# A decoder layer on one core: TensorE's waits per PSUM bank, and four instruction lists put together anew

## The chip, the cores and the metric

The program runs on one core of one Trainium2 chip. TensorE multiplies and writes PSUM (8 banks of 512 fp32 columns), VectorE and ScalarE read PSUM and do the elementwise work, GpSimd works in SBUF only, and the sync engine issues the transfers. The metric is the time of one execution in microseconds of device time, the median of the runs. The profile is of one execution, with its own time.

## The reference

For each of 8 batches of 256 tokens of width 256:

```python
x = x + mamba2(layernorm(x))            # in_proj 1288 columns, 4-tap convolution + silu, softplus(dt),
                                        # scan over 8 heads of 64 with state 128, gate, rms norm, out_proj
x = x + xattn(layernorm(x), ctx)        # 12 heads of 64, q and k layer-normed over 768, softmax, Wo + bo
x = x + ffn(layernorm(x))               # act_quant(x) @ weight_quant(W_gate/up).T, relu(g)**2 * u,
                                        # act_quant(h) @ weight_quant(W_down).T, inner width 1024
```

The scan is computed as products over two chunks of 128 tokens with decay matrices. `act_quant` scales a row by 127 / max|x| and rounds it, `weight_quant` rounds weights to -1, 0, 1 times their mean size. The sizes that matter: tokens as two tiles of 128 rows, 768 query/key/value columns, 1024 hidden columns.

## The kernel before

All weights are loaded once. A batch goes through three stages: the mixer (steps with m), the attention (k for keys and values, q for queries, h for heads, o for its output) and the feed-forward (f). Each engine has a dictionary of steps, and a list of names that it works through in order; an engine stops at a step until the semaphores that the step names have their counts. So the four lists are the schedule. `FIRST` is the list for batch 0, `ORDER` is one turn and is run for i = 1 to 7, `LAST` is what remains, with the batch written out. In a turn the mixer is at batch i, keys, values and queries at i - 1, the output of the attention and the feed-forward at i - 2 (`LAGS`; a further "-1" in an item takes one more). So three batches are in flight, and one turn holds one feed-forward, one attention, one mixer.

The step names on TensorE: m3 transposes the normalised x (line 583), m5 and mx0 to mx5 are the dt and convolution columns of the input projection (635, 625), m9a/m9b the gate columns (643), m12 and m13 small products, m13d and m14 the differences for the decay (660), m15a/b transposes of the inputs (682), m18a/b the mixing products (692), m19 the product across the chunks (701), m21a/b transposes of the gated result (708), m23a/b the output product (719). k3 transposes the context, k5/k5b is the key projection, k11/k11b the value projection (600), k9 and q9 the wide transposes of normalised keys and queries (592), q3 transposes the normalised x, q5/q5b is the query projection (600). hs0 to hs5 are scores of head pairs (782), ht0 to ht11 transposes of the probabilities (795), hw0 to hw5 the weighing of values (809), hr and hb the row sums (817, 824), o2a/b the output (834). f3 transposes the rounded input, f50 to f53 are gate and up products (858), f11a/b transposes of the rounded hidden values (870), f13a/b the down product (880).

On VectorE hx0 to hx5 are the maxima (1398), f50 to f53 the products relu squared times up (1471), f6/f7 the hidden maxima and scales (1478), f10a/b the rounding (1499), f12a/b the copy of the transposed values (1505), f14 the output (1514), m24 and o3 the two residual sums (1339, 1425), q6/q7 the query statistics (1165). On ScalarE he0 to he11 are the exponentials (1055), hc0 to hc11 the copies of transposed probabilities (1065), hg the copies of the weighed values (1073), f50 to f53 relu and square (1082), f9a/b the hidden scaling (1090). GpSimd does inverse roots, the decay steps (515), xsum (510), xw (528), the skip products (535) and xres (550).

PSUM: A0 to A3 serve the mixer, the values and the feed-forward in turn, C0 to C3 keys, queries and attention. Since a bank is used by several stages, the first step of a stage waits until the stage before has read all its banks. For example, line 620 ff.:

```python
            def m3(b):
                pe.wait_ge(*at(xn_ready, b, NT))
                pe.wait_ge(*at(v_ready, b))
                if not (isinstance(b, int) and b < 2):
                    pe.wait_ge(*at(out_ready, b - 1))
```

`at(event, b, n)` is the semaphore with the count of b finished batches plus n. m3 writes A0 alone, but waits for the whole output of the batch two before, whose product lies in A3.

Of the kernel before, what the change touches and what calls it, by code (L numbers as in the profile page):

```python
# [18 lines left out]
BF16 = mybir.dt.bfloat16  # L19
# [3 lines left out]
P = 128  # L23
# [43 lines left out]
def decoder_layer(nc, x, ctx_in, cols_in, rows_in, in_proj_t, out_proj_t, wq_in, wk_in, wv_in, wo_in,  # L67
                  w_gate_t, w_up_t, w_down_t, out):
    ctx = ExitStack()
    with ctx:  # L70
# [111 lines left out]
        raw_up = qbuf[:, :]  # L182
# [36 lines left out]
        hq = sb("hq", [P, NT, FF], BF16)  # L219
        hqT = sb("hqT", [P, NF, TOKENS], BF16)  # L220
# [7 lines left out]
        def e(name, count=1):  # L228
# [143 lines left out]
                   "m15b hs4 ht7 hw2 m18a ht8 hs5").split(),  # L372
# [3 lines left out]
                    "md3 hc7 he8 he9 hc8 hc9 he10").split(),  # L376
# [11 lines left out]
            "pe": ("m3 m5 k3 mx0 mx1 mx2 mx3 k5 mx4 mx5 k5b m9a m12 m9b m13d m15a m15b m13 m14 m18a k9 w3 m19 m18b "  # L388
                   "m21a m21b m23a m23b k11 q3 q5 q5b q9 k11b").split(),
            "act": ("m4 k4 ma0 ma1 ma2 m7 mh0 ma3 mh1 w0 ma4 ma5 mh2 w1 w2 m10a m10b mh3 m13 mh4 md0 mh5 md1 k7 "  # L390
                    "m16a m16b md2 md3 k8 m22a m21a m21b k10 k10c m22b q4 k12a w7 w8 w9 q7 q8 q10 k12b").split(),
            "dve": ("m0 k0 m2 k2 m6 m7 m8 k6 m10 mi0 m11 k7 mi1 mi2 m11a m11b k8 mi3 mi4 mi5 m14 m17a m15 m16 m19a "
                    "m17b w3 m20a m20b m19b m20c k10 m20d m22 w4 m24 q0 q2 w5 w6 q6 q7 q8 q10 q10c").split(),
            "pool": ("m1 k1 k6 m11 k7 m12 m18a m3 m18 m18b m22 q2 q1 q6 q7").split(),
# [1162 lines left out]
```

## Time and profile before

| | |
|---|---|
| median of 3 runs | 725.41 us (724.64 to 728.18) |
| the profiled execution | 725.12 us, its span 723.1 us |
| TensorE busy | 631.1 us (87%), mean granted clock 0.976 |
| TensorE weight loads busy | 422.6 us (58%) |
| VectorE busy | 513.5 us (71%) |
| ScalarE busy | 409.0 us (57%) |
| GpSimd busy | 137.9 us (19%) |

The page divides the span into 40 slices and gives each engine's share in tenths. The chain that ended last spends 55% of the span on TensorE, 15% on VectorE and 5% each on ScalarE and GpSimd; 18% of it is time in which the profile shows no wait. Rows of a timeline merge consecutive instructions of one kind; a matmul on fp32 appears as two. A row of the windows gives the window, its length, the busy us (and instructions) of TensorE, of its weight loads, VectorE, ScalarE and GpSimd, then the granted clock, the DMA share and GB/s. A bracket at a row's end tells how long the engine was idle ahead of it and what released it.

### The profile page before, as it was taken

What the parts mean: (1) busy time and instruction counts of PE and PEld (TensorE: products, weight loads), DVE (VectorE), ACT (ScalarE), POOL (GpSimd) and SP (SyncE); (2) the same over time, 40 slices, a digit from 0 to 9 for tenths busy, and PEclk for the clock granted to TensorE, in tenths of its full rate; (3) what the DMA queues carried; (4) which work ended last, traced back from release to release, by engine and by line L of the source; (5) the groups of instructions that cost most, each with busy time, mean ns of one, the idle gap of its engine ahead of it and who ended that gap; (6) DMA issues with size and microseconds to landing.
All of it is one profiled execution on the core that took longest, in us unless ns stands there. A gap on an engine that the chain in (4) does not pass through costs nothing.

```text
span 723.1 us, 10233 instructions
## 1 busy us (share of the span) xinstructions
PE 631.1 (87%) x3458; PEld 422.6 (58%) x3466; DVE 513.5 (71%) x1325; ACT 409.0 (57%) x1003; POOL 137.9 (19%) x142
## 2 busy tenths in 40 slices
PE   2967899979998899979999899989999899976755
PEld 2554657746675656746675566746675566744442
DVE  2876587679857887688847887688857796663445
ACT  1744486267736486266846487276845486265703
POOL 1241032101501024200501023400512022200000
PEclk9989999999999999999999999999999999998986
DMA  8400000000000001000000000000000000000000
GB/s 323 166 30 0 1 1 30 0 7 10 30 2 0 15 2 30 0 1 16 1 30 0 15 1 1 29 1 16 1 30 0 16 1 1 1 0 1 0 15 15
DMA packets 10851, 15.25 MB, mean 21 GB/s; under 512 B 688, under 2 KB 9264, under 8 KB 10800
## 3 DMA queue, kind: packets, MB, share of 16 engines
q1 hardware_dynamic: 10800, 14.61, 5.8%
q8 instruction: 28, 0.46, 0.2%
q14 instruction: 23, 0.19, 0.1%
HBM read 12.51 MB, written 2.10 MB: 20 GB/s over the span
## 4 chain that ended last, share of the span: by engine, by line
PE 55%; issue 18%; DVE 15%; ACT 5%; POOL 5%; DMA 1%; SPq 0%; POOLq 0%; DVEq 0%; ACTq 0%
PE bank L600 10%; PE bank L834 5%; PE bank L809 5%; PE bank L782 4%; PE bank L719 4%; PE bank L795 4%; PE bank L692 3%; PE bank L643 3%; PE bank L660 2%; PE bank L625 2%; DVE conv L1234 2%; PE bank L592 2%; PE bank L858 2%; PE bank L583 2%; POOL steps L515 2%
## 5 line engine op out<-in xcount | busy, mean ns | idle before, releaser
L1055 ACT ACTIVATE pbuf<-bank,negmax 128x256 f32<-128x256 f32 x192 | 89.2, 477 | 18.4 <-DVE negmax L1398 15.9
L1398 DVE TENSOR_REDUCE negmax<-bank 128x4 f32<-128x1024 f32 x48 | 58.7, 1223 | 35.8 <-PE bank L782 35.8
L1065 ACT ACTIVATE pbuf<-bank 128x512 f32<-128x512 f32 x96 | 58.0, 604 | 33.9 <-PE bank L795 33.8
L1234 DVE SCALAR_TENSOR_TENSOR conv<-bank,cols,conv 128x255 f32<-128x255 f32 (+1 forms) x144 | 64.2, 470 | 3.8 <-ACT conv L924 3.6
L795 PE MATMUL bank<-ident,pbuf 128*128 128x128 f32 x384 | 60.9, 281 | 6.7 <-ACT pbuf L1065 3.8
L795 PEld LDWEIGHTS bank<-ident,pbuf 128*128 128x128 f32 x384 | 43.5, 143 | 34.4 <-issue 28.1
L994 ACT ACTIVATE kn<-bank,k_shift,k_rstd 128x512 f32<-128x512 f32 x16 | 12.5, 779 | 87.3 <-DVE k_shift L1176 87.3
L782 PE MATMUL bank<-kT,qT 64*128 64x256 f32 x384 | 55.1, 406 | 3.2 <-ACT pbuf L1055 3.0
L515 POOL TENSOR_TENSOR steps<-upto,dta 128x1024 f32<-128x1024 f32 x16 | 32.8, 2064 | 130.2 <-DVE dta L1222 130.2
L809 PE MATMUL bank<-pbuf,vals 128*64 128x256 f32 x384 | 50.3, 390 | 0.0
L625 PE MATMUL bank<-xnT,w_in 128*128 128x256 f32 x192 | 48.5, 397 | 0.8
L782 PEld LDWEIGHTS bank<-kT,qT 64*128 64x128 f32 x384 | 33.3, 187 | 22.4 <-issue 10.3
L600 PE MATMUL bank<-w_q,xhT 128*128 128x512 f32 (+1 forms) x128 | 44.0, 489 | 1.2 <-issue 1.2
L600 PE MATMUL bank<-w_v,cT 128*128 128x512 f32 (+1 forms) x128 | 43.5, 492 | 1.1 <-DVE x L1339 1.1
L834 PE MATMUL bank<-w_o,oT 128*128 128x256 f32 x192 | 42.8, 379 | 0.2 <-DVE oT L1416 0.2
L600 PE MATMUL bank<-w_k,cT 128*128 128x512 f32 (+1 forms) x128 | 42.8, 486 | 0.0
L625 PEld LDWEIGHTS bank<-xnT,w_in 128*128 128x128 f32 x192 | 35.7, 195 | 9.0 <-DVE conv L1234 2.5
L1055 ACT ACTIVATION_READ_ACCUMULATOR pbuf<-bank,negmax 128x1 f32 x192 | 40.0, 208 | 0.0
L834 PEld LDWEIGHTS bank<-w_o,oT 128*128 128x128 f32 x192 | 36.3, 190 | 5.3 <-issue 0.5
L924 ACT ACTIVATE conv<-bank,cols 128x256 f32<-128x256 f32 x48 | 26.7, 575 | 22.0 <-PE bank L625 22.0
L600 PEld LDWEIGHTS bank<-w_v,cT 128*128 128x128 f32 x128 | 24.5, 193 | 18.8 <-issue 17.2
L600 PEld LDWEIGHTS bank<-w_q,xhT 128*128 128x128 f32 x128 | 23.8, 190 | 18.6 <-issue 16.7
(208 smaller groups left out, 1341.6 us busy)
## 6 DMA issues: line engine op xcount, KB each, us to landing
x_sb<-in_x SPq DMA_DIRECT2D x8, 256.0 KB, 2.7
c_sb<-in_ctx SPq DMA_DIRECT2D x8, 256.0 KB, 3.0
out<-y_out SPq DMA_DIRECT2D x8, 256.0 KB, 2.2
w_in<-in_in_proj_t SPq DMA_DIRECT2D x1, 1288.0 KB, 7.0
pbuf<-in_w_gate_t SPq DMA_DIRECT2D x1, 1024.0 KB, 14.1
qbuf<-in_w_up_t SPq DMA_DIRECT2D x1, 1024.0 KB, 13.6
hid<-in_w_down_t SPq DMA_DIRECT2D x1, 1024.0 KB, 14.4
w_k<-in_wk SPq DMA_DIRECT2D x1, 768.0 KB, 8.7
```

The costliest lines, as they stand in the source:

```text
L515: pool.tensor_tensor(steps[:, c, :, :], upto[:, None, :].to_broadcast([P, HEADS, P]), dta[:, c, :, None].to_broadcast([P, HEADS, P]), ALU. ...
L600: last = pe.matmul(bank[:, 0:n1 - n0], xT[:, k, t * P:(t + 1) * P], w[:, k, n0:n1], start=(k == 0), stop=(k == ND - 1))
L625: last = pe.matmul(bank[:, 0:TOKENS], w_in[:, k, INNER + m * P:INNER + (m + 1) * P], xnT[:, k, :], start=(k == 0), stop=(k == ND - 1))
L719: last = pe.matmul(A3[:, t * DIM:(t + 1) * DIM], ygT[:, k, t * P:(t + 1) * P], w_out[:, k, :], start=(k == 0), stop=(k == NI - 1))
L782: last = pe.matmul((C0, C1)[i][:, t * TOKENS:(t + 1) * TOKENS], qT[p0:p0 + QDIM, p, t * P:(t + 1) * P], kT[p0:p0 + QDIM, p, :], start=True ...
L795: last = pe.transpose(C2[:, j * TOKENS + t * P:j * TOKENS + (t + 1) * P], prob[:, n % 2, t, j * P:(j + 1) * P], ident[:, :])
L809: last = pe.matmul(C3[QDIM * i:QDIM * (i + 1), c0:c0 + TOKENS], vals[:, j, QDIM * h:QDIM * (h + 1)], probT[:, h % 4, j, :], start=(j == 0) ...
L834: last = pe.matmul(C3[:, t * DIM:(t + 1) * DIM], oT[:, k, t * P:(t + 1) * P], w_o[:, k, :], start=(k == 0), stop=(k == NQ - 1))
L1055: last = act.activation(prob[:, n % 2, t, :], (C0, C1)[n % 2][:, t * TOKENS:(t + 1) * TOKENS], ACT.Exp, bias=negmax[:, n, t:t + 1], accum_ ...
L1065: act.activation(probT[:, n % 4, :, :], C2[:, :].rearrange("p (j t) -> p j t", j=NT), ACT.Copy).then_inc(probT_ready[0], 1)
L1234: dve.scalar_tensor_tensor(conv[:, m, back:TOKENS], (A2, A3, A0, A1, A2, A3)[m][:, 0:TOKENS - back], col("conv_w", m * TAPS + k), conv[:, ...
L1398: dve.tensor_reduce(negmax[:, 2 * p:2 * p + 2, :], C01[:, :, :].rearrange("p h (t j) -> p h t j", t=NT), op=ALU.max, axis=AX.X, negate=Tru ...
```

## The change

1. Waits of TensorE steps are split by the bank that the step writes: m3 waits for the hidden products (last read of A0), m5 for the first transposed hidden copy (A1), mx0 for both (A2), mx1 for the output (A3); likewise k3, k5, k11/k11b, q5/q5b, the scores, ht0, hw0, f3 and f50.
2. hq and hqT, the rounded hidden values and their transpose, move into a buffer shared with the raw up weights, which had been under the queries; a wait of ScalarE's q7 in the first batch goes.
3. All lists (FIRST, ORDER, LAST; four engines) are written anew. Where a turn is cut changes too: before it begins with ht9 of the batch in the heads, now with hs3.

```diff
-        raw_up = qbuf[:, :]
...
-        hq = sb("hq", [P, NT, FF], BF16)
-        hqT = sb("hqT", [P, NF, TOKENS], BF16)
+        hbuf = sb("hbuf", [P, ND * FF])
+        raw_up = hbuf[:, :]
+        hq = hbuf[:, 0:FF].bitcast(BF16).rearrange("p (t n) -> p t n", t=NT)
+        hqT = hbuf[:, FF:2 * FF].bitcast(BF16).rearrange("p (k t) -> p k t", k=NF)
...
-            "pe": ("ht9-1 hw3-1 m18b-1 ht10-1 m19-1 k3 ht11-1 hw4-1 hw5-1 hr-1 m21a-1 m21b-1 hb-1 m23a-1 m23b-1 o2a "
-                   "o2b k5 k5b k11 k11b k9 f3 q3 f50 f51 f52 f53 q5 f11a q5b f11b f13a f13b m3 q9 m5 mx0 hs0 mx1 "
...
+                   "m19-1 ht10-1 m18b-1 ht11-1 hw4-1 hw5-1 hr-1 m21a-1 k3 hb-1 m21b-1 m23a-1 o2a o2b k5 m23b-1 k5b "
+                   "k11 k11b f3 k9 f50 f51 q3 f52 f53 q5 m3 q5b f11a f11b m5 f13a mx0 f13b q9 hs0 mx1 mx2 mx3 ht0 "
...
             def m3(b):
...
-                if not (isinstance(b, int) and b < 2):
-                    pe.wait_ge(*at(out_ready, b - 1))
+                if b >= 2:
+                    pe.wait_ge(*at(hid_ready, b - 1))
...
             def xbc(m):
                 def step(b):
+                    if m < 2 and b >= 2:
+                        pe.wait_ge(*(at(hqT_ready, b - 1), at(out_ready, b - 1))[m])
...
             def m5(b):
...
+                if b >= 2:
+                    pe.wait_ge(*at(hqT_ready, b - 2, 1))
...
             def k3(b):
-                pe.wait_ge(*at(prob_ready, b))
+                if b >= 1:
+                    pe.wait_ge(*at(prob_ready, b - 1, QHEADS - 1))
...
             def k5(b):
-                pe.wait_ge(*at(oT_ready, b))
+                if b >= 1:
+                    pe.wait_ge(*at(oT_ready, b - 1, 2))
...
             def k11(b):
-                pe.wait_ge(*at(x1_ready, b, NT))
+                pe.wait_ge(*at(cT_ready, b, ND))
+                pe.wait_ge(*at(yoff_read, b, 1))
+                pe.wait_ge(*at(ygT_ready, b, 1))
                 project((A0, A1), cT, w_v, 0, v_psum)
             def k11b(b):
+                pe.wait_ge(*at(x1_ready, b, NT))
                 project((A2, A3), cT, w_v, 1, v_psum)
...
             def q5(b):
-                pe.wait_ge(*at(kT_by_act, b, 4))
+                pe.wait_ge(*at(kT_by_act, b, 2))
...
             def q5b(b):
+                pe.wait_ge(*at(kT_by_act, b, 4))
...
             def scores(p):
-                    if p == 0:
-                        pe.wait_ge(*at(qT_by_act, b, 2))
-                        pe.wait_ge(*at(qT_by_dve, b, 4))
-                    else:
+                    pe.wait_ge(*(at(qT_by_dve, b, 2), at(qT_by_act, b, 2), at(qT_by_dve, b, 4))[p // 2])
+                    if p >= 1:
                         pe.wait_ge(*at(prob_ready, b, 2 * p))
...
             def f3(b):
-                pe.wait_ge(*at(v_ready, b + 1 if isinstance(b, int) and b == BATCH - 1 else b + 2))
+                if b < BATCH - 1:
+                    pe.wait_ge(*at(v_ready, b + 1, 1))
+                else:
+                    pe.wait_ge(*at(v_ready, b + 1))
...
             def gate_up(u):
                     if u == 0:
+                        if b < BATCH - 1:
+                            pe.wait_ge(*at(v_ready, b + 2))
...
             def q7(b):
-                if isinstance(b, int) and b == 0:
-                    act.wait_ge(s_wq, 2)
```

What the lists issue, at three places. Line numbers of the two kernels differ (870 and 897 are both the transposes of rounded hidden values, 880 and 907 the down product, 858 and 885 gate and up).

TensorE in the first turn that holds a feed-forward, from the query projection on (xhT, xn: normalised x for the queries and for the next mixer; hq, hqT: hidden values; qbuf: normalised queries), before:

```order
L600 MATMUL bank<-w_q,xhT 128x512 x2
L600 MATMUL bank<-w_q,xhT 128x256 x2
L870 MATMUL bank<-identb,hq 128x128 x8
L600 MATMUL bank<-w_q,xhT 128x512 x2
L600 MATMUL bank<-w_q,xhT 128x256 x2
L870 MATMUL bank<-identb,hq 128x128 x8
L880 MATMUL bank<-q_down,hqT 128x256 x16
L583 MATMUL bank<-ident,xn 128x128 x4
L592 MATMUL bank<-ident,qbuf 128x128 x12
L635 MATMUL bank<-w_in,xnT 128x8 x4
L625 MATMUL bank<-xnT,w_in 128x256 x2
```

and now (hbuf: hidden values):

```order
L610 MATMUL bank<-w_q,xhT 128x512 x2
L610 MATMUL bank<-w_q,xhT 128x256 x2
L593 MATMUL bank<-ident,xn 128x128 x4
L610 MATMUL bank<-w_q,xhT 128x512 x2
L610 MATMUL bank<-w_q,xhT 128x256 x2
L897 MATMUL bank<-identb,hbuf 128x128 x16
L649 MATMUL bank<-w_in,xnT 128x8 x4
L907 MATMUL bank<-q_down,hbuf 128x256 x8
L637 MATMUL bank<-xnT,w_in 128x256 x2
L907 MATMUL bank<-q_down,hbuf 128x256 x8
L602 MATMUL bank<-ident,qbuf 128x128 x12
L800 MATMUL bank<-kT,qT 128x256 x4
```

The transposes of xn, the dt columns and the first convolution product now stand among the hidden transposes and the down products, and the query transposes behind both halves of the down product.

TensorE in the last pass, from the last batch's query path to its first scores (kn, xh: keys and x normalised; fq: rounded input of the feed-forward), before:

```order
L858 MATMUL bank<-q_gate,fqT 128x512 x2
L858 MATMUL bank<-q_up,fqT 128x512 x2
L858 MATMUL bank<-q_gate,fqT 128x512 x2
L858 MATMUL bank<-q_up,fqT 128x512 x2
L600 MATMUL bank<-w_q,xhT 128x512 x2
L600 MATMUL bank<-w_q,xhT 128x256 x2
L600 MATMUL bank<-w_q,xhT 128x512 x2
L600 MATMUL bank<-w_q,xhT 128x256 x2
L592 MATMUL bank<-ident,qbuf 128x128 x12
L858 MATMUL bank<-q_gate,fqT 128x512 x2
L858 MATMUL bank<-q_up,fqT 128x512 x2
L782 MATMUL bank<-kT,qT 128x256 x4
```

and now:

```order
L593 MATMUL bank<-ident,xh 128x128 x4
L602 MATMUL bank<-ident,kn 128x128 x12
L610 MATMUL bank<-w_q,xhT 128x512 x2
L610 MATMUL bank<-w_q,xhT 128x256 x2
L610 MATMUL bank<-w_q,xhT 128x512 x2
L610 MATMUL bank<-w_q,xhT 128x256 x2
L610 MATMUL bank<-w_v,cT 128x512 x2
L610 MATMUL bank<-w_v,cT 128x256 x2
L602 MATMUL bank<-ident,qbuf 128x128 x12
L593 MATMUL bank<-identb,fq 128x128 x4
L800 MATMUL bank<-kT,qT 128x256 x4
L885 MATMUL bank<-q_gate,fqT 128x512 x2
```

The gate and up products, which stood between the key transposes and the query projection, have gone behind the first scores (kT, qT); the second half of the value projection has come between the projections and the query transposes.

GpSimd in the first pass (steps: input of the decay; xt: skip product; xw: chunk input; k_rstd, y_rstd: inverse roots), before:

```order
L502 TENSOR_TENSOR k_rstd<-k_var,minus_half 128x1
L515 TENSOR_TENSOR steps<-upto,dta 128x1024
L502 TENSOR_TENSOR k_rstd<-k_var,minus_half 128x1
L515 TENSOR_TENSOR steps<-upto,dta 128x1024
L535 TENSOR_TENSOR xt<-xt,rows 128x512
L510 TENSOR_TENSOR xsum<-x_sb,xn 128x512
L528 TENSOR_TENSOR xw<-xdt,edge 128x512
L535 TENSOR_TENSOR xt<-xt,rows 128x512
```

and now:

```order
L525 TENSOR_TENSOR steps<-upto,dta 128x1024
L512 TENSOR_TENSOR k_rstd<-k_var,minus_half 128x1
L520 TENSOR_TENSOR xsum<-x_sb,xn 128x512
L525 TENSOR_TENSOR steps<-upto,dta 128x1024
L512 TENSOR_TENSOR k_rstd<-k_var,minus_half 128x1
L538 TENSOR_TENSOR xw<-xdt,edge 128x512
L545 TENSOR_TENSOR xt<-xt,rows 128x512 x2
```

xsum stands ahead of the second decay step, and xw ahead of both skip products.

## Rows read from the trace of the kernel before

**Rows 1.** The page's slices: granted clock of TensorE in tenths of full speed, 40 slices.
```profile
PEclk9989999999999999999999999999999999998986
```

**Rows 2.** Windows: the first pass, one steady turn, the end; busy us by engine.
```profile
0.00:78.00 78.00, 51.95 (x204) 35.23 (x205) 49.27 (x138) 35.43 (x60) 19.03 (x29) 0.93 0.33 120
324.00:406.00 82.00, 76.72 (x436) 51.66 (x434) 62.87 (x166) 49.60 (x125) 15.00 (x15) 1.00 0.03 11
650.00:723.00 73.00, 46.35 (x274) 29.26 (x275) 34.01 (x69) 31.62 (x82) 0.70 (x1) 0.83 0.02 8
```

**Rows 3.** TensorE's waits, 370 to 452 us (total us, times, longest us).
```profile
PE bank L870 <- DVE hq L1499: 1.8, 2, 1.1
PE bank L858 <- DVE hid L1471: 1.5, 2, 1.2
PE bank L583 <- DVE y_out L1514: 1.1, 1, 1.1
PE bank L880 <- DVE hqT L1505: 0.5, 1, 0.5
PE bank L858 <- DVE fqT L1464: 0.3, 1, 0.3
```

**Rows 4.** Timeline of TensorE in two turns (start us, us, line, operation, shapes, count).
```profile
370.30 3.72 PE L719 MATMUL bank<-w_out,ygT 128*128 128x256 f32 x16
...
379.04 5.32 PE L600 MATMUL bank<-w_k,cT 128*128 128x512 f32 x16
...
389.36 1.47 PE L592 MATMUL bank<-ident,kn 128*128 128x128 f32 x12
...
391.80 0.38 PE L858 MATMUL bank<-q_gate,fqT 128*128 128x512 bf16 x1 [0.30 <-DVE fqT L1464]
...
412.40 1.13 PE L782 MATMUL bank<-kT,qT 64*128 64x256 f32 x8
...
494.35 1.13 PE L782 MATMUL bank<-kT,qT 64*128 64x256 f32 x8
```

**Rows 5.** Timeline of VectorE in the feed-forward stretch.
```profile
389.36 0.43 DVE L1450 TENSOR_SCALAR fq<-fn 128x512 bf16<-128x512 f32 x1
...
393.94 0.69 DVE L1471 TENSOR_TENSOR hid<-relu,bank 128x512 f32<-128x512 f32 x1 [1.52 <-ACT relu L1084]
...
395.27 0.68 DVE L1471 TENSOR_TENSOR hid<-relu,bank 128x512 f32<-128x512 f32 x1
...
403.88 0.68 DVE L1499 TENSOR_SCALAR hq<-hid 128x1024 bf16<-128x1024 f32 x1
```

**Rows 6.** Timeline of TensorE in the last pass.
```profile
625.38 5.32 PE L600 MATMUL bank<-w_k,cT 128*128 128x512 f32 x16
...
650.86 2.82 PE L592 MATMUL bank<-ident,qbuf 128*128 128x128 f32 x12 [3.64 <-ACT qbuf L995]
...
654.87 1.13 PE L782 MATMUL bank<-kT,qT 64*128 64x256 f32 x8 [0.16 <-DVE qT L1382]
...
663.74 1.74 PE L782 MATMUL bank<-kT,qT 64*128 64x256 f32 x8 [2.10 <-ACT pbuf L1055]
...
686.06 0.31 PE L817 MATMUL bank<-ident,rinv 128*96 128x128 f32 x1
```

**Rows 7.** Timelines of GpSimd, VectorE and TensorE in the first pass.
```profile
39.35 1.96 POOL L535 TENSOR_TENSOR xt<-xt,rows 128x512 f32<-128x512 f32 x1 [4.56 <-DVE xdt L1293]
41.27 2.26 POOL L510 TENSOR_TENSOR xsum<-x_sb,xn 128x512 f32<-128x512 f32 x1
43.49 1.49 POOL L528 TENSOR_TENSOR xw<-xdt,edge 128x512 f32<-128x512 f32 x1
...
43.12 0.96 DVE L1293 TENSOR_TENSOR xdt<-xt,dt 128x512 f32<-128x512 f32 x1
...
45.99 1.89 PE L692 MATMUL bank<-xdt,decay 128*128 128x64 f32 x16
```

**Rows 8.** Windows: two microseconds of the last pass.
```profile
664.00:666.00 2.00, 2.00 (x11) 1.25 (x10) 0.46 (x1) 0.17 (x1) 0.00 (x0) 0.53 0.00 0
```

More of the change, by code:

```diff
@@ L368, in decoder_layer @@
         ORDER = {
[3 rows of a table removed]
-                   "m15b hs4 ht7 hw2 m18a ht8 hs5").split(),
[3 rows of a table removed]
-                    "md3 hc7 he8 he9 hc8 hc9 he10").split(),
[3 rows of a table removed]
-                    "m10 m11 mi1 hx2 m11a mi2 m11b mi3").split(),
-            "pool": ("m1-4 k7-4 q6-4 q7-4 m11-4 m12-4 m18a-4 m18-4 m3-4 q2-4 k1-4 m18b-4 m22-4 f1-3 k6-3 q1-3").split(),
[3 rows of a table added]
+                   "mx4 mx5 hs1 ht1 m9a m9b ht2 hs2 ht3 m12 hw0 hw1 ht4 m13d").split(),
[4 rows of a table added]
+                    "f52 f53 k10c f9a f9b m4 q7 q8").split(),
[3 rows of a table added]
+                    "f52 f53 f7 f10a q6 f10b f12a q7 f12b q8 q10 m6 f14 hx0 m7").split(),
@@ L382, in decoder_layer @@
+            "pool": ("m18b-11 q7-17 k7-13 m12-12 m18-18 q6-16 m18a-13 q2-12 q1-15 m3-7 k6-10 f1-9 m11-7 k1-17 "
+                     "m22-11 m1-6").split(),
         }
-        LAGS = {"m": 0, "k": 1, "k0": 0, "k1": 0, "k2": 0, "q": 1, "h": 1, "o": 2, "f": 2}
+        LAGS = {"m": 0, "k": 1, "k0": 0, "k1": 0, "k2": 0, "q": 1, "h": 1, "o": 2, "f": 2, "w": 1}
         MOST = 2
         FIRST = {
[L388 to L394, printed above, removed]
+            "pe": ("m3 m5 mx0 mx1 mx2 k3 mx3 mx4 mx5 k5 m9a m9b m12 k5b m13d m15a m13 m14 m15b w3 m19 m18a m18b "
+                   "m21a m21b k9 m23a m23b k11 q3 q5 q5b q9 k11b").split(),
+            "act": ("m4 ma0 ma1 ma2 k4 ma3 mh0 m7 mh1 ma4 ma5 w0 mh2 mh3 w1 m10a m13 mh4 m10b mh5 w2 md0 m16a k7 "
+                    "md1 k8 md2 m16b md3 m21a m21b m22a k10 m22b q4 k10c w7 w8 w9 q7 q8 q10 k12a k12b").split(),
+            "dve": ("m0 m2 k0 m6 k2 m7 m8 mi0 mi1 m10 mi2 m11 mi3 m11a k6 mi4 mi5 m11b k7 m17a k8 m14 m15 w3 m17b "
+                    "m16 m19a m20a m20b m19b m20c m20d m22 w4 m24 q0 k10 q2 w5 w6 q6 q7 q8 q10 q10c").split(),
+            "pool": ("m1 k1 m11 k6 m3 m12 k7 m18 m18a m18b m22 q2 q1 q6 q7").split(),
@@ L395, in decoder_layer @@
         }
         LAST = {
[4 rows of a table removed]
-                   "o2a@7 o2b@7 f3@7 f50@7 f51@7 f52@7 f53@7 f11a@7 f11b@7 f13a@7 f13b@7").split(),
[3 rows of a table removed]
-                    "f9b@6 hc9@7 he10@7 he11@7 hc10@7 hg1@7 hc11@7 hg2@7 f50@7 f51@7 f52@7 f53@7 f9a@7 f9b@7").split(),
[4 rows of a table removed]
-                    "f0@7 f2@7 f4@7 f2s@7 f50@7 f51@7 f6@7 f52@7 f53@7 f7@7 f10a@7 f10b@7 f12a@7 f12b@7 f14@7").split(),
[4 rows of a table removed]
-                     "f1@7").split(),
[5 rows of a table added]
+                   "f50@7 f51@7 f52@7 f53@7 f11a@7 f13a@7 f11b@7 f13b@7").split(),
[6 rows of a table added]
+                    "f9b@6 hc9@7 he10@7 he11@7 hc10@7 hc11@7 hg2@7 f50@7 f51@7 f52@7 f53@7 f9a@7 f9b@7").split(),
[5 rows of a table added]
+                    "f2s@7 f50@7 f51@7 f6@7 f52@7 f53@7 f10a@7 f7@7 f12a@7 f10b@7 f12b@7 f14@7").split(),
[6 rows of a table added]
+                     "m18a@7 m18b@7 m22@7 q2@7 q1@7 f1@6 k6@7 k7@7 q6@7 q7@7 f1@7").split(),
@@ L424, in turn @@
                     b = i - LAGS.get(name, LAGS[name[0]]) - int(more or 0)
-                    if isinstance(b, int) and (b < 0 or b >= BATCH or b == 0 and name in first):
+                    if b < 0 or b >= BATCH or b == 0 and name in first or b > 0 and name[0] == "w":
                         continue
@@ L802, in step @@
                     pe.wait_ge(*at(probT_ready, b, 2 * p + 2))
+                    if p == 0:
+                        pe.wait_ge(*at(qT_by_dve, b, 4))
                     if p >= 2:
```

4 lines of the change are left out of this document (3 added, 1 removed), and 52 rows, old and new, of tables (LAST, ORDER).

## The prediction

> **What bounds the kernel now.** I read the page's slices first: TensorE's granted clock is full except near both ends [rows 1]. The windows tell three regimes apart: in a steady turn TensorE works 76.7 of 82 us, in the first pass 52 of 78, in the last 73 us only 46 [rows 2]. Of 5.3 us idle per steady turn no single wait is long. The waits of one turn sum to 5.2 us (1.8, 1.5, 1.1, 0.5, 0.3), and all of them stand in the feed-forward stretch, for VectorE's results: hidden values, their rounding, the transposed hidden copy, the output [rows 3]. So the chain relu, square, product, maximum, scale, round, transpose bounds that stretch, TensorE's own work bounds the rest of a turn, and latency bounds both ends.
>
> The places I compute with: T, where the key projection begins (379.04), and S, where the next batch's first scores begin (412.40). S recurs at 494.35, so a turn lasts 82 us [rows 4]. T to S is 33.4 us: 5.2 of the waits above, about 1.0 of pipeline drain (seven restarts of some 0.15, the difference between a group's start-to-start time and its row's length; an estimate), and 27.2 of work. S to T is 48.6 us and has practically no wait.
>
> **The steady turn.** No matmul, activation or vector operation goes. TensorE is given other work for its gaps. After T come the key projection, now with the second half of the mixer's output product among it, the value projection, the transposes of the rounded input (f3, moved ahead of the key transposes), k9, two gate/up steps, q3, the other two, q5, m3, q5b, f11a, f11b, m5, f13a, mx0, f13b, q9, S. New to the stretch is only m23b, half of a row of 3.72 us [rows 4], 1.8 us; it leaves the S to T part. I walked this list with the old durations and the chains of the other engines:
> - f3 needs the rounded input. Before, it was ready at 389.8, 10.75 us after T [rows 5]. The second key half now comes 1.8 later and its statistics stand ahead of the rounding, so 12.6. TensorE arrives at 10.3 + 1.8 = 12.1. Wait 0.45.
> - The third gate/up step needs the first product. From the first gate matmul to that product's end is 391.80 to 394.63, 2.8 us [rows 4, 5]. Two steps and q3 cover 2.1. Wait 0.7.
> - The fourth needs the second product, 1.3 us after the first (394.63 to 395.95, [rows 5]), one step of 0.86 covers part. Wait 0.35.
> - f11b needs the second rounded half, which came 8.6 us after the second product (395.95 to 404.57, [rows 5]), 0.6 of it for a transposed copy that now stands behind it: 8.0. From the second product on TensorE has the fourth step, q5, m3, q5b and f11a, 0.9 + 2.6 + 0.5 + 2.6 + 0.4 = 7.0 us. Wait 1.0.
> - m5 waits for the first transposed copy 0.15, mx0 for the second 0.4, S for the query copy 0.3.
>
> The sum of waits is 3.35, and T to S becomes 27.2 + 1.8 + 3.4 = 32.4. Minus the 1.8 that S to T loses, the stretch shrinks from 33.4 to 30.6: **2.8 us per turn**. The split waits on banks are what allows it: m3 used to wait for the whole output (1.1 us, [rows 3]) and now only for the hidden products; m5, mx0 and mx1 wait each for their own bank.
>
> S to T costs 0 in my sum. Its list is permuted within the same work (m9a and m9b together, hw0 and hw1 together, m15a ahead). I followed each score step back over the exponentials and the maximum: the slack left is 0.2 to 0.5 us in four of the five, so it holds but is thin. Its bounds are 0.4 gained (the small waits of before) and 1.5 lost. Behind a late exponential stand the transpose, the weighing and everything after it, because each queue is in order.
>
> S to S contains the feed-forward stretch six times at this price (turns 2 to 7): 6 x 2.8 = 16.8, taken as **17**; bounds 5 and 22, the latter if waits were 2.5.
>
> **The last pass.** Before, from the last key projection (625.38) to the last batch's first scores (654.87) is 29.5 us, with a wait of 3.64 us ahead of the query transposes [rows 6]. Here the feed-forward of the batch before stands between the projections, before and behind. Now all of it but f3 goes behind the scores, and the second value half goes between q5b and q9. The work in the stretch is k5 and k5b 5.2, k11 2.6, q3 0.4, k9 1.3, q5 and q5b 5.2, k11b 2.6, q9 1.3, f3 0.2: 18.8 us. Waits: q3 for the normalised keys 1.0, q5 for the scaled copies 0.9, q9 for the normalised queries 1.1, S 0.1; sum 21.9. That is 7.6 less. What moved must fit under the scores, where the stretch to the row sums took 31.2 us (654.87 to 686.06, [rows 6]). It brings 2.6 us to TensorE and three relu/square pairs to ScalarE, of 1.3 us each (the first two products stand 1.33 apart, [rows 5]); ScalarE works only 31.6 of the last 73 us [rows 2]. Free at best, 3.8 at worst; I take 0, as there is idle time between exponentials. At the very end, the first half's down projection no longer waits for the second half's rounding, some 0.4. Total **8**, bounds 3 and 11.
>
> **The first pass.** GpSimd's queue is in order. At 39.35 it did the skip product (1.96), then xsum (2.26), then xw (1.49), for which TensorE waited until 45.0 [rows 7]. Now xsum stands earlier, in a hole, and xw ahead of the skip product. xw could be done 4.2 us sooner. What follows is then bound by the second scaled input instead: that was ready at 44.1, and the mixing product that needs it started late, in the group of 45.99 to 47.7, only behind xw's product and the first half; that gives near 2.8 (its own 1.0 after 44.1 ends at 45.1, against 47.9). I take **3**, bounds 0 (the later chain over the folded weights holds it) and 6 (earlier convolutions: the six products are no longer split by the keys' transposes).
>
> **Costed at nothing.** hq and hqT share a buffer with the raw up weights, the queries another; the size stays. The wait that goes from ScalarE's q7 in the first batch stood behind all three ternary conversions in ScalarE's own queue, and still does, so nothing is freed. "w" in the table of lags skips nothing, since the repeated lists have no w. The loads of x and c are issued from the sync queue behind xsum and the normalised context; both remain a half turn ahead of their readers.
>
> **Sum.** The profiled execution took 725.1 us (span 723.1 and 2.0 around it), against a median of 725.4. 725.1 - 17 - 8 - 3 = **697 us**.
>
> **Rivals.**
> - *The waits move, half the gain.* VectorE works in order and is busy 62.9 of 82 us [rows 2], more densely in the stretch. xn, the key scaling and the size products now stand ahead of the first hidden product, and any of them late makes everything behind late. Against it: they have their inputs early. Each turn then gains 1.1, the last pass 5, the first 2: 725.1 - 6.6 - 5 - 2 = 711.5.
> - *The clock falls in the last scores.* After a wait of 2.10 us, eight score matmuls took 1.74 us instead of 1.13, and after 3.64 twelve transposes took 2.82 [rows 6], instead of 1.47 in a turn [rows 4], with a granted clock of 0.53 around the former [rows 8]: that is the lower of the two levels, 1.2 GHz. The moved matmuls should fill such holes; if they fall between them the six score steps stretch by 1.3 each: 697 + 8 = 705.
> - *Slower: the score rhythm.* In S to T each of six score steps waits for the exponentials, with 0.2 to 0.5 us of slack. If ScalarE's new order (m10a ahead of he3, mh4 and mh5 ahead of hc4, three md among the copies) made each late by 1 us net, 6 turns lose 36 us and the time is 697 + 36 = 733. It decides from 28/36, 0.8 us per step. For it: the order is tight. Against it: the same work and sequence of needs as before, where these waits came to nearly nothing in a turn [rows 3].
> - *Nothing changes.* The chain of the feed-forward simply takes its length whatever is put in its gaps: 725. Against it: TensorE must do the filler anyway, and it now has less left to do after the chain.
>
> The Trainium skill (TensorE: Matmul & The Clock Gate, section "What's actually happening") says that the throttled clock is the default and activity releases it. By it, the shorter wait ahead of the last query transposes would leave them at full clock, 1.3 us less (2.82 against 1.47), a time of 696; the traces here show that fall after a long wait, and no wait in a steady turn that caused one. It leaves my sum as it is.
>
> **Numbers.** Forecast 0.57, its own range 690 to 705; half the gain 0.22; clock 0.10; nothing 0.05; rhythm 0.06. The first three are faster: 0.89. Within 0.5% (what a measurement here can tell from no change) 0.05, slower 0.06. The range 687 to 714 holds the first three with their bounds and leaves out the last two and the tails.
>
> **What would show it.** S to S near 79.2 instead of 82, with TensorE idle near 2.5 per turn; the waits for the hidden products, rounding and output of 5.2 turned to about 3.4, none for the output. The last key projection to the last first scores near 22. xw done near 41. I am wrong if waits for the exponentials or the transposed copies sum to more than 1 us in a turn, or if VectorE's first hidden product comes more than 3.5 us after the first gate matmul.

## The result and the profile after

| | before | after |
|---|---|---|
| median (4 runs each, taken together) | 725.28 us | 694.62 us (693.48 to 695.04) |
| ratio, 95% interval | | 0.9562 (0.9541 to 0.9584) |
| profiled execution, its span | 725.12, 723.1 us | 695.04, 693.0 us |

The forecast of 697 us is 2.4 us off. That is closer than its terms deserve: the steady turns gave what was forecast, by two errors that cancel (below), the first pass gave more than twice its term, and the last pass less than its term. The last two errors have opposite signs.

Three windows of the kernel after, to be read against [rows 2] (columns as there):

```profile
0.00:70.00 70.00, 51.61 (x208) 36.14 (x208) 47.63 (x140) 35.31 (x60) 18.70 (x30) 0.95 0.37 134
230.00:309.00 79.00, 76.36 (x436) 51.99 (x435) 59.94 (x164) 49.11 (x125) 17.32 (x16) 1.00 0.04 11
620.00:693.00 73.00, 48.20 (x297) 29.28 (x295) 38.42 (x85) 36.71 (x91) 1.24 (x2) 0.88 0.02 8
```

In a turn TensorE works 76.4 us (76.7 before), but in 79 instead of 82: 2.6 us are idle, 5.3 were. In the end stretch it works 48.2 of 73 us, hardly more than the 46 of before.

TensorE's waits in one turn after (234.4 to 313.3; total us, times, longest us), against [rows 3]:

```profile
PE bank L897 <- DVE hbuf L1524: 0.9, 1, 0.9
PE bank L885 <- DVE hid L1496: 0.8, 1, 0.8
PE bank L593 <- DVE fq L1475: 0.3, 1, 0.3
PE bank L800 <- DVE qT L1407: 0.2, 1, 0.2
```

They sum to 2.2 us where 5.2 stood; the wait for the output and that for the transposed hidden copy are gone. The places T (start of the key projection) and S (start of the next batch's first scores) of the prediction in TensorE's timeline after, against [rows 4]:

```profile
155.48 1.13 PE L800 MATMUL bank<-kT,qT 64*128 64x256 f32 x8 [0.22 <-DVE qT L1407]
...
201.99 2.74 PE L610 MATMUL bank<-w_k,cT 128*128 128x512 f32 x8
...
214.51 0.40 PE L593 MATMUL bank<-identb,fq 128*128 128x128 bf16 x4 [0.32 <-DVE fq L1475]
...
216.06 0.59 PE L885 MATMUL bank<-q_gate,fqT 128*128 128x512 bf16 x2
...
219.16 0.60 PE L885 MATMUL bank<-q_gate,fqT 128*128 128x512 bf16 x2 [0.77 <-DVE hid L1496]
...
228.25 0.62 PE L897 MATMUL bank<-identb,hbuf 128*128 128x128 bf16 x8 [0.86 <-DVE hbuf L1524]
...
234.41 1.13 PE L800 MATMUL bank<-kT,qT 64*128 64x256 f32 x8 [0.22 <-DVE qT L1407]
...
313.37 1.13 PE L800 MATMUL bank<-kT,qT 64*128 64x256 f32 x8 [0.21 <-DVE qT L1407]
```

S to S is 78.93 us (155.48 to 234.41), S to T 46.51, T to S 32.42. Four of the six turns are like this one; such a turn, without extra time, is called clean below. The first of the six took 79.87 and the fourth 80.4; in both the granted clock had fallen for a while (0.50 in 75:77, 0.79 in 386:394).

By place, the two timelines account for all 30.1 us of the spans:

| stretch | before | after | gained | forecast |
|---|---|---|---|---|
| start to the first batch's first scores | 83.45 | 75.61 | 7.8 | 3 |
| six turns, S to S | 492.68 | 476.00 | 16.7 | 17 |
| S of batch 7 to the last S | 78.74 | 72.62 | 6.1 | |
| last S to the end | 68.23 | 68.77 | -0.5 | |
| the last two together | | | 5.6 | 8 |

### The profile page after: what moved, and what is told of

It is laid out like the page before. It is cut to its first block, busy times and chain, and to the rows that moved or that the text cites. A ratio compares the mean times of both kernels' runs of the same rounds, so it can differ in the third digit from the quotient of the medians.

```text
span 693.0 us, 10301 instructions
## 1 busy us (share of the span) xinstructions
PE 628.7 (91%) x3466; PEld 424.4 (61%) x3466; DVE 503.2 (73%) x1325; ACT 406.4 (59%) x1003; POOL 140.0 (20%) x142
## 4 chain that ended last, share of the span: by engine, by line
PE 66%; DVE 19%; issue 9%; ACT 4%; POOL 2%; DMA 1%; SPq 0%; DVEq 0%; POOLq 0%; ACTq 0%
PE bank L800 7%; PE bank L610 6%; PE bank L831 6%; PE bank L815 6%; PE bank L856 5%; PE bank L637 5%; PE bank L657 4%; PE bank L733 4%; PE bank L674 4%; PE bank L706 4%; DVE hmax L1503 2%; PE bank L602 2%; PE bank L907 2%; DVE conv L1259 2%; DVE hid L1496 2%
## 5 line engine op out<-in xcount | busy, mean ns | idle before, releaser
L525 POOL TENSOR_TENSOR steps<-upto,dta 128x1024 f32<-128x1024 f32 x16 | 30.7, 1932 | 134.3 <-DVE dta L1247 134.3
L637 PE MATMUL bank<-xnT,w_in 128*128 128x256 f32 x192 | 51.0, 411 | 1.1 <-DVE conv L1259 0.2
L831 PE MATMUL bank<-pbuf,vals 128*64 128x256 f32 x384 | 48.9, 388 | 0.6 <-ACT oT L1098 0.4
L545 POOL TENSOR_TENSOR xt<-xt,rows 128x512 f32<-128x512 f32 x16 | 29.2, 1828 | 29.2 <-DVE xdt L1318 29.2
```

The lines of the kernel that those rows point to most:

```text
L525: pool.tensor_tensor(steps[:, c, :, :], upto[:, None, :].to_broadcast([P, HEADS, P]), dta[:, c, :, None].to_broadcast([P, HEADS, P]), ALU. ...
L545: pool.tensor_tensor(xd[:, c, :].rearrange("p (h d) -> p h d", h=HEADS), xt[:, c, :].rearrange("p (h d) -> p h d", h=HEADS), rows[:, ROW[" ...
L637: last = pe.matmul(bank[:, 0:TOKENS], w_in[:, k, INNER + m * P:INNER + (m + 1) * P], xnT[:, k, :], start=(k == 0), stop=(k == ND - 1))
L831: last = pe.matmul(C3[QDIM * i:QDIM * (i + 1), c0:c0 + TOKENS], vals[:, j, QDIM * h:QDIM * (h + 1)], probT[:, h % 4, j, :], start=(j == 0) ...
```

## The experiments

Twelve kernels ran, each timed beside the kernel before. First, the change was cut in two.

**Waits alone.** All lists from the kernel before, waits and buffers from the changed one:

```diff
# in short, the lists themselves are left out
-        ORDER, FIRST, LAST = lists of the changed kernel
+        ORDER, FIRST, LAST = lists of the kernel before
```

> The changed kernel's waits and buffers with all four lists (first, repeated, last) of the kernel before: the waits alone. Theory: almost every wait is inferred where the old order puts the step, only the transposes of the next batch's normalised input (m3) no longer stand for the output, 1.1 us a turn; with what is late next behind it some 0.8 of it is gained six times, 720 us, ratio 0.993. Rival (the waits are worth nothing without the lists): 725, ratio 1.000. Rival (the waits carry the gain and the lists little): under 710.

723.0 us, ratio 0.9953 (0.9936 to 0.9970), so neither of the two rivals holds. The theory's mechanism shows in the trace: in one turn of it these waits are listed, and none for the output:

```profile
PE bank L890 <- DVE hbuf L1517: 1.8, 2, 1.1
PE bank L878 <- DVE hid L1489: 1.5, 2, 1.2
PE bank L900 <- DVE hbuf L1523: 0.5, 1, 0.5
```

T to S is 32.33 us instead of 33.36, six times 1.0. Some of that is lost in the first pass, where the first scores came 3.9 us later than before: the key projection already began 1.0 us later, the query projections took 6.79 us instead of 5.40, and the value projection behind them 1 us more, with a granted clock of 0.61 in 64:68 and 0.50 in 78:80 (before, 1.00 in both). So the waits alone are worth 1 us a turn with the old order.

**Five waits wide again.** This is the changed kernel with five of its waits as they were.

```diff
-                pe.wait_ge(*at(prob_ready, b - 1, QHEADS - 1))      # k3
+                pe.wait_ge(*at(prob_ready, b))
-                pe.wait_ge(*at(oT_ready, b - 1, 2))                 # k5
+                pe.wait_ge(*at(oT_ready, b))
-                pe.wait_ge(*at(yoff_read, b, 1))                    # k11, and ygT_ready
+                pe.wait_ge(*at(x1_ready, b, NT))
-                pe.wait_ge(*at(kT_by_act, b, 2))                    # q5
+                pe.wait_ge(*at(kT_by_act, b, 4))
-                    pe.wait_ge(*at(v_ready, b + 1, 1))              # f3
+                    pe.wait_ge(*at(v_ready, b + 2))
```

> The changed kernel with five of its narrowed waits made wide again (k3 for all exponentials, k5 for all attention copies, k11 for both halves of the mixer's result, q5 for all four key copies, f3 for both value halves); those that the new order needs stay narrow (m3, m5, mx0, mx1, the score steps). Theory: none of the five is the last to be met where it stands, so 694.6 us, within 1. Rival (each costs a few tenths in a turn): 697 to 700.

721.9 us, ratio 0.9934 (0.9906 to 0.9963): my theory fell, 27 us off. With the new order, most of the gain hangs on these waits. Its ten executions spread from 715.8 to 725.1 us, with a mean granted clock of 0.98 at the short end and 0.97 at the long one, so some of the 27 us is the clock's. The trace is of one of 716.0; in it the clean turn is 81.8 us, 2.8 more than in the changed kernel. TensorE's waits in one turn of it:

```profile
PE bank L610 <- ACT kT L1034: 2.6, 1, 2.6
PE bank L593 <- ACT vals L1054: 1.1, 1, 1.1
PE bank L881 <- DVE hid L1492: 0.8, 1, 0.8
```

ScalarE's new list puts its last key copy (k10c) behind the four relu pairs. q5, asked to wait for four copies instead of two, stands until those are through. The next run took q5's wait by itself.

```diff
-                pe.wait_ge(*at(kT_by_act, b, 2))                    # q5
+                pe.wait_ge(*at(kT_by_act, b, 4))
```

> The changed kernel with one wait made wide again: the first query projection (q5) stands for all four key copies of ScalarE instead of two. With five waits wide the time was 721.9, and a turn showed 2.6 us of waiting at q5, 1.1 at f3 for the second value half, and the eight matmuls behind q5's wait took 4.44 us. Theory (q5 alone carries it: wait 2.6, 1.8 of slower matmuls, and f11b's 0.9 vanishes, 3.5 a turn; f3's 1.1 a turn stands apart): 694.6 + 6 x 3.5 = 715 us. Rival (ScalarE's copies come at a fixed time after the key projection, so without f3's wait q5's only gets longer): 722. Rival (f3's wait was the one that mattered): 701.

714.35 us, ratio 0.9823 (0.9800 to 0.9846): by the medians q5's wait carries 20 of the 27 us, and the other four 8, of which only f3's shows in a turn. In clean turns, which are free of the clock, it is 2.1 us a turn for q5 (81.05 instead of 78.93) and 0.7 for the other four (81.8 instead of 81.05). The number is the first theory's, but its per-turn sum was put together wrongly: I had read the slower matmuls in one turn of the run with five wide waits (4.44 us) and charged them to each, while its other five have 2.82. In this run T to S is 34.55 us in four of the six turns, 2.1 over the changed kernel, and 36.2 in the other two. The difference is in TensorE's timeline, with the windows behind the wait:

```profile
228.23 2.82 PE L610 MATMUL bank<-w_q,xhT 128*128 128x512 f32 x8 [2.56 <-ACT kT L1038]
...
309.31 4.38 PE L610 MATMUL bank<-w_q,xhT 128*128 128x512 f32 x8 [2.56 <-ACT kT L1038]
...
309.00:311.00 2.00, 1.70 (x2) 0.84 (x3) 1.85 (x6) 1.15 (x3) 0.00 (x0) 0.51 0.00 0
...
228.00:230.00 2.00, 1.77 (x4) 0.87 (x5) 1.90 (x6) 1.15 (x2) 0.00 (x0) 1.00 0.00 0
```

The same 2.56 us of waiting, in the same place of the program, cost nothing more in one turn and 1.6 us more in the next. After it the granted clock was 1.00 once (2.4 GHz) and 0.51 once (1.2 GHz).

**The filler.** The next kernel put the three steps of the next batch back behind the feed-forward block.

```diff
-q5 m3 q5b f11a f11b m5 f13a mx0 f13b q9 hs0
+q5 q5b f11a f11b f13a f13b m3 q9 m5 mx0 hs0
```

> The changed kernel, but in the repeated list of TensorE the three steps of the next batch (m3, m5, mx0) stand behind both down projections again (f11a f11b f13a f13b m3 q9 m5 mx0). Theory (work in the gaps is the gain): f11b's wait grows to 1.5 us, f13a and f13b wait 0.5 and 0.7 for the transposed copies, so a turn is about 1.0 longer, 6 x 1.0: 700.6 us. Rival (the gain comes from the order on VectorE and the split waits, the filler does nothing): 694.6.

732.3 us, ratio 1.0078 (1.0055 to 1.0101), slower than the kernel before. Neither theory allowed that. The trace showed q9 waiting 2.9 us a turn for ScalarE's normalised queries: ScalarE does the copy of m3's transposes (m4) ahead of them, and m4 now came late. It was a fault of the experiment, and an example of one list that no longer fits another. With m4 moved along on ScalarE:

```diff
-f9a f9b m4 q7 q8
+f9a f9b q7 q8 m4
```

> The changed kernel with the three steps of the next batch (m3, m5, mx0) behind both down projections on TensorE (f11a f11b f13a f13b m3 q9 m5 mx0), and on ScalarE the copy of m3's transposes (m4) behind the two query normalisations (q7, q8). In the run where m4 stayed ahead of them, q9 waited 2.9 us a turn for ScalarE and the time was 732.3. Theory (work in the gaps is the gain): q9's wait goes, what stays are longer waits at f11b (1.3) and f13a or f13b (0.9), so a turn is 1.1 to 1.5 over the changed kernel: 701 to 704 us. Rival (filler is worth nothing): 694.6. Rival (q9 still waits, the cause of 732 was not m4): 732.

700.1 us, ratio 0.9631 (0.9614 to 0.9649); T to S 33.61 instead of 32.42. So the late m4 was the cause of q9's wait, which is gone. The two longest of TensorE's waits in one turn of it:

```profile
PE bank L897 <- DVE hbuf L1524: 1.3, 1, 1.3
PE bank L907 <- DVE hbuf L1530: 0.9, 1, 0.9
```

Both are as expected: m3 covered part of f11b's wait, and mx0 all of f13b's. These three steps are worth 1.1 us in a clean turn (80.07 instead of 78.93).

The other piece of filler was m23b:

```diff
-m23a-1 o2a o2b k5 m23b-1 k5b
+m23a-1 m23b-1 o2a o2b k5 k5b
```

> The changed kernel with the second half of the mixer's output product (m23b, 1.8 us) back in front of the output projection (o2a) in the repeated list, out of the feed-forward stretch. In the forecast it was the one piece of work that is new to the stretch. Theory A (it only shifts: the rounded input comes 1.8 us sooner with it, so f3's wait of 0.3 stays; the stretch is 1.8 shorter and the other part 1.8 longer): 694.6. Theory B (it fills a gap of the stretch, 0.5 to 1.0 us a turn): 698 to 701.

702.05 us, ratio 0.9659 (0.9630 to 0.9688): it fills. S to T grew by 1.65 us, but T to S shrank by 0.8 only, since f3 now waited 1.23 us instead of 0.32. The rounding of the input began 11.2 us after T instead of 12.0, so only 0.8 of the 1.65 us was given back. That is 0.85 a turn, 5.1 of the 7.4 us between the medians. In the trace the rest lies in two turns of 82.9 and 81.2 us, in which the granted clock fell (0.71 in 154:158, 0.83 in 470:480).

**The first pass.** This is the kernel before with the four FIRST lists of the changed one.

> The kernel before with the changed kernel's four lists for the first batch, nothing else. Theory: the first pass is worth by itself what the traces show at the first scores of the second batch, 7.8 us: 717.5, ratio 0.989. Rival (my forecast for it): 3 us, 722.3. Rival (it is given back in the second turn, which was built for the old end of the first list): 725.

Ratio 0.9900 (0.9864 to 0.9936), which is 7.3 us; the medians are only 4.9 apart, and its five executions spread from 716.1 to 721.4. The profiled one is the longest. It has the first scores 6.2 us sooner and the six turns behind as before, so nothing is given back there, and 6.2 is more than the 3 of my forecast: both rivals fall. It then loses 2.4 us in the last pass, with a granted clock of 0.50 in 645:650, around the last batch's first scores. Two of the edits were then tried alone.

```diff
-            "dve": ("m0 k0 m2 k2 ...
+            "dve": ("m0 m2 k0 k2 ...
```

> The kernel before with one step moved: in VectorE's first list the normalised input (m2) ahead of the context's statistics (k0), as the changed kernel has it. In the changed kernel the first normalised input comes 2.9 us sooner. Theory (a plain shift of the whole first pass): 725.4 - 2.9 = 722.5. Rival (the first pass is bound later, by the folded weights or GpSimd's queue, and takes it back): 725.4.

Ratio 0.9958 (0.9936 to 0.9981), 3.0 us with an interval from 1.4 to 4.6. The context's statistics had kept VectorE standing 3.33 us for a transfer while x was there. The trace has the normalised input 3.5 us sooner, but the first scores only 1.8, so part of the 3.5 is taken back on the way.

```diff
-            "pool": ("m1 k1 k6 m11 k7 m12 m18a m3 m18 m18b ...
+            "pool": ("m1 k1 m11 k6 m3 m12 k7 m18 m18a m18b ...
```

> The kernel before with the changed kernel's first list on GpSimd alone (xsum ahead, the scaled cross input ahead of the skip product). Theory (what my forecast took for the first pass: the product of the scaled cross input no longer waits, then the second scaled input bounds): 725.4 - 3 = 722.4. Rival (all of the 7.8 us that the two traces show there): 717.6. Rival (nothing without the other engines' lists): 725.4.

Ratio 1.0075 (1.0052 to 1.0098), 5.4 us slower, which no theory had. The rows, from GpSimd and VectorE:

```profile
31.19 1.90 POOL L515 TENSOR_TENSOR steps<-upto,dta 128x1024 f32<-128x1024 f32 x1 [18.37 <-DVE dta L1222]
33.05 0.56 POOL L502 TENSOR_TENSOR k_rstd<-k_var,minus_half 128x1 f32<-128x1 f32 x1
...
33.64 1.22 DVE L1176 SCALAR_TENSOR_TENSOR k_shift<-k_mv,k_rstd 128x1 f32<-128x1 f32 x1 [2.52 <-POOL k_rstd L502]
```

The key's inverse root now stands behind the step product, VectorE's old list wants it early, and TensorE waits 4.45 us for the gate behind it, 0.85 before. The four products behind that wait took 3.75 us instead of 1.96, so part of the loss is the clock's. In this pair of orders GpSimd's list loses 5.4 us; among the four new lists it stands in a first pass that gains.

**The ends, improved.** The profile after named two places: the last feed-forward block, and the first pass, where q9 waited 3.64 us and m3 waited 1.46 for the input.

```diff
# in short: the moved items of the lists
 FIRST pe    -q5 q5b q9 k11b      +q5 q5b k11b q9
 FIRST act   -q7 q8 q10 k12a k12b +q7 q8 k12a k12b q10
 FIRST dve   -q8 q10 q10c         +q8
 LAST dve    -f10a@7 f7@7 f12a@7 f10b@7  +f7@7 f10a@7 f10b@7 f12a@7
 LAST pe     -f11a@7 f13a@7 f11b@7 f13b@7 +f11a@7 f11b@7 f13a@7 f13b@7
```

> The changed kernel with its ends reordered, the steady turns untouched. First pass: TensorE's second value projection (k11b) ahead of the query transposes (q9), ScalarE's value copies ahead of its query copy, and VectorE's query copies behind the next batch's statistics and normalised input, as in the other turns. There q9 waited 3.6 us and the next input's transposes (m3) waited for xn at 71.6. Theory: xn is ready near 66.4, the first scores come at 70 to 71 instead of 75.6, 5 us. Last pass: VectorE's second maximum (f7) ahead of the first rounding, both roundings ahead of the copies, both transposes ahead of the down projections, as the kernel before had it. Theory: from the first gate matmul to the store 17.1 us instead of 18.6, 1.5 us. Together 688 us. Rival for the first pass (q9 is bound by the normalised queries at 64.7 in any case, and the first scores only follow it): 2 us. Rival for the end (the old tail was shorter for another reason, such as its clock): 0 us.

688.5 us, ratio 0.9474 (0.9448 to 0.9500). TensorE in its first pass:

```profile
64.52 1.53 PE L602 MATMUL bank<-ident,qbuf 128*128 128x128 f32 x12 [1.07 <-ACT qbuf L1022]
66.22 0.66 PE L593 MATMUL bank<-ident,xn 128*128 128x128 f32 x4 [0.18 <-DVE xn L1183]
...
69.58 1.13 PE L800 MATMUL bank<-kT,qT 64*128 64x256 f32 x8
```

The first scores come 6.0 us sooner than in the changed kernel, and the next turn is 1.0 shorter: its first eight score matmuls took 1.13 us, where the changed kernel, with a granted clock of 0.50 in 75:77, has 2.08. The tail gave 0.9, not 1.5: its last S to the end is 67.8 us instead of 68.8.

**The clock at the end.**

```diff
+            def warm(n):
+                def step(b):
+                    for _ in range(n):
+                        pe.matmul(C0[:, 0:BANK], identb[:, :], q_gate[:, 0, 0:BANK], start=True, stop=True)
+                return step
+ LAST pe: 24 ahead of f3@7, 2 of f50@7, 5 of f52@7, 2 of f53@7, 12 of f11a@7, 5 of f13a@7, 2 of f13b@7
```

> The changed kernel with matmuls whose result nobody reads put into TensorE's waits of the last feed-forward block (24 ahead of the transposed input, 2 to 12 ahead of the steps behind it). There the granted clock was 0.50 in 670:675 and 685:693, the first four gate/up products took 1.0 to 1.06 us per pair instead of 0.59, each down projection 1.9 instead of 1.03. Theory (the clock costs this at the end, and TensorE's being busy keeps it): first gate step 0.4, second transposes 0.45, second down projection 0.85, and some of the others, 2.0 to 2.6 us: 692.3. Rival (the products are not on the path, or the matmuls are in their way): 694.6 to 696.

692.36 us, ratio 0.9529 (0.9505 to 0.9553). Last down projection and a window of the changed kernel:

```profile
687.63 1.89 PE L907 MATMUL bank<-q_down,hbuf 128*128 128x256 bf16 x8 [0.79 <-DVE hbuf L1530]
...
670.00:675.00 5.00, 3.73 (x12) 1.38 (x12) 1.70 (x7) 1.17 (x2) 0.00 (x0) 0.50 0.00 0
```

and of this one:

```profile
685.97 1.05 PE L908 MATMUL bank<-q_down,hbuf 128*128 128x256 bf16 x8 [0.35 <-DVE hbuf L1538]
...
670.00:675.00 5.00, 3.98 (x22) 1.53 (x19) 2.61 (x11) 1.57 (x3) 0.00 (x0) 1.00 0.00 0
```

The granted clock stayed at 1.00, and the same eight matmuls took 1.05 instead of 1.89 us. In the traces the last S to the end is 3.1 us shorter; 2.3 are left in the medians.

**All of it.**

```diff
# in short: on top of the two edits above, with the unread matmuls of the end slightly changed
+            def still(b):
+                for _ in range(3):
+                    pe.matmul(A2[:, :], identb[:, :], q_gate[:, 0, 0:BANK], start=True, stop=True)
 ORDER pe    -q5b f11a f11b    +q5b f11a y3 f11b      (y3 = still)
```

> Everything that paid, in one kernel: the two reordered ends (688.5 us), the matmuls that nobody reads in the waits of the last feed-forward block (2.3 us off in the run with the other tail; 24, 2, 5, 2, 20 and 2 of them here), and three more of the same kind in each repeated turn ahead of the transposes of the second rounded hidden half (f11b, which waits 0.86 us). Theory: the end gains 2.0 to 2.5 again; the turn of 80.4 us in which the granted clock fell for once among turns of 78.9 becomes 78.9 if the wait ahead of f11b is what brings the clock down, 1.5: 684.5 us, and 686 if that turn stays. Rival (the three stand in the way of f11b's transposes and each turn gets 0.2 to 0.5 longer): 687 to 689.

683.9 us (683.47 to 684.13), ratio 0.9423 (0.9410 to 0.9436): the fastest, 10.7 us under the changed kernel. Its granted clock is 0.997 on average. All six turns take 78.9 us; the changed kernel, the one with both ends and the one with the warm tail each have one of 80.4 or 80.5. This fits that the three matmuls keep the clock up, but it is not shown: a fall that comes once in six turns may have been missed by chance in one profiled execution, and the run with m4 moved has no such turn either (five of 80.1), without these matmuls.

## Why the prediction came out as it did

**The steady turn: right in its place and size, but by two errors that cancel.** T to S was 32.4 us as walked (201.99 to 234.41), and the clean turn fell from 81.8 to 78.9, 2.8 forecast. The waits came to 2.2 instead of 3.35 (f3 0.32 for 0.45, f11b 0.86 for 1.0, the third gate step 0.77 for 0.7, S 0.22 for 0.3, the fourth gate step, m5 and mx0 none). Against that stands a term that was lost: the prediction splits the old stretch into 5.2 of waits, 1.0 of drain at the restarts and 27.2 of work, but its new stretch is 27.2 + 1.8 + 3.4 and has no drain any more. The measured stretch less its waits is 30.2 us, so 1.2 stand over 27.2 + 1.8. With the drain kept in, the same walk would have given 1.8 us a turn and, with the other terms as they were, 703 in all; that the two errors are of one size is luck. Over the six turns more offsets cancelled: two turns of before were 0.7 and 1.1 us longer than the clean ones, at a granted clock of 1.00, and no turn of the changed kernel is longer in this way; two turns of the changed kernel lost 0.9 and 1.4 to the clock.

The rival "the waits move, half the gain" feared a late first hidden product. It was done 3.05 us after the first gate matmul, where 2.8 stood before, and the waits shrank by 3 us.

**What the steady gain consists of: half seen.** I had called m3's narrow wait what allows it. With the old lists the waits give 1.0 us a turn, with the new lists the three early steps give 1.1 and m23b 0.85. These are not parts of one sum, and what the new orders of VectorE and ScalarE give by themselves was not tried. What I had not seen is that q5's and f3's waits carry the new lists: wide again, q5's costs 20 us and the other four 8 by the medians, or 2.1 and 0.7 in a clean turn. My walk went through q5 without a wait and did not say that the narrowed one is the reason.

**S to T, costed at 0: right.** It became 46.5 us where 48.4 to 49.1 stood, which is the 1.8 of m23b and the longer turns of before. The turn listed above has no wait for exponentials, so the slower rival (733) had nothing to show. The rival "nothing changes" fell with the clean turn of 78.9.

**The first pass: wrong in size, 7.8 for 3, beyond its bound of 6.** The step that failed is "what follows is then bound by the second scaled input instead: that was ready at 44.1". I held that time fixed, but it had come out of the same chain, and it moved too. Rows after, from GpSimd, VectorE and TensorE:

```profile
26.49 2.01 POOL L525 TENSOR_TENSOR steps<-upto,dta 128x1024 f32<-128x1024 f32 x1 [14.88 <-DVE dta L1247]
...
33.55 1.04 POOL L538 TENSOR_TENSOR xw<-xdt,edge 128x512 f32<-128x512 f32 x1 [0.49 <-DVE xdt L1318]
...
36.63 0.69 DVE L1318 TENSOR_TENSOR xdt<-xt,dt 128x512 f32<-128x512 f32 x1
...
35.84 1.10 PE L715 MATMUL bank<-xw,cb_off 128*128 128x512 f32 x2
```

The second scaled input was ready at 37.3 instead of 44.1 [rows 7], and xw at 34.6, where I had expected 41. I had also missed that VectorE's normalised input stood behind the context's statistics and so behind a transfer (3.0 us when tried alone, 1.8 in its trace). The bound of 6 rested on convolution products no longer split by the keys' transposes. In the lists it is the first key projection (k5, 2.7 us) that has left their midst, and the context's transposes (k3) that now stand in it. How the rest of the 7.8 divides among the lists no run shows.

**The last pass: mechanism right, 5.6 for 8.** Rows of TensorE after, against [rows 6]:

```profile
601.53 5.32 PE L610 MATMUL bank<-w_k,cT 128*128 128x512 f32 x16
...
610.59 0.63 PE L593 MATMUL bank<-ident,xh 128*128 128x128 f32 x4 [1.16 <-ACT kn L1022]
...
622.48 1.53 PE L602 MATMUL bank<-ident,qbuf 128*128 128x128 f32 x12 [1.06 <-ACT qbuf L1022]
...
624.23 1.13 PE L800 MATMUL bank<-kT,qT 64*128 64x256 f32 x8
...
659.22 5.42 PE L856 MATMUL bank<-w_o,oT 128*128 128x256 f32 x24 [0.22 <-DVE oT L1441]
...
681.64 0.83 PE L897 MATMUL bank<-identb,hbuf 128*128 128x128 bf16 x8 [3.21 <-DVE hbuf L1524]
...
684.13 1.86 PE L907 MATMUL bank<-q_down,hbuf 128*128 128x256 bf16 x8 [1.66 <-DVE hbuf L1530]
```

The key projection to the last first scores took 22.7 us, 21.9 forecast. The three waits ahead of S were 1.16, 0.92 and 1.06, 3.1 as forecast. The missing 0.8 is TensorE time that my sum of 18.8 and 3.1 left out, some of it the drain of 0.15 at each restart, the term that the steady turn had lost too. The stretch ahead of it was 0.7 longer. From the last S to the output projection the time fell from 35.5 to 35.0 us: the moved work cost nothing, as taken. The term with the wrong sign is the very end, "some 0.4" of gain. From the output projection on it took 1.05 us more: VectorE's first copy stands behind the second maximum (f7), and f13a waited 1.66 us for it. Putting the old order back gave 0.9. No run tried the last list's move of the gate steps by itself; it is read from the traces alone.

**The clock.** The rival "the clock falls in the last scores" did not happen: 624:640 has a granted clock of 1.00. The query transposes there took 1.53 us instead of 2.82 [rows 6] after a wait of 1.06 instead of 3.64. The Trainium skill (TensorE: Matmul & The Clock Gate, section "What's actually happening") says that the throttled clock is the default and activity lifts it. By that I had written 696 for this place. The traces agree, and the run with the unread matmuls, with 1.00 where 0.50 stood, is its clearest case. But "no wait in a steady turn that caused one" held for the kernel before only:

```profile
386.00:394.00 8.00, 7.58 (x50) 6.00 (x52) 4.07 (x15) 2.47 (x4) 1.03 (x2) 0.79 0.01 2
...
388.81 2.04 PE L637 MATMUL bank<-xnT,w_in 128*128 128x256 f32 x4
```

Here four matmuls took 2.04 us that take 1.13 in the other turns, with no longer wait before them than 0.86 us. What brought the clock down there the runs do not show.

## What to carry to other kernels

Splitting a wait by bank is worth little by itself (1 us a turn) and a new order is worth little without it (with five waits wide, 4 to 5 us are left of 31 by the medians): look which wait the new order would meet first, and price the two together. When a queue's order is changed, walk the chain behind it with every time moved, not with one end held at its old place. A sum that comes out right can hide two errors: carry every term of the old stretch into the new one. And lists for several engines are one object: two partial moves here made the kernel slower than doing nothing (732 us each), because another engine's list had the same steps in another sequence.

## What the runs showed of the hardware that was not expected

The same wait has no fixed price: 2.56 us at q5 was followed by a clock of 1.00 in one turn and 0.51 in the next, 1.6 us apart. In the changed kernel six turns have the same waits, none over 0.86 us, and one of them lost 1.4 us. Whole first passes differ by it too (the query projections of 5.40 us took 6.79 in the run with the waits alone). So turns are best compared by their clean value, and a difference of 1 to 3 us in one profiled execution is first looked up in the granted clock. TensorE's idle time close to an end can be filled with matmuls that nobody reads, and that gave 2.3 us here.
